# Post-norm attention and FWHT feed-forward layer on eight cores: the down projection as block products, and residual transposes by DMA

### Which function is being tuned?

```python
x = _layernorm(x + attn(x, Wq, bq, Wk, bk, Wv, bv))
# feed-forward, INTER = 8192, SCALE = 64
h = fwht(x * SU_ug) / SCALE
up   = h @ W_up.T   * (Wscale_ug[:INTER] * SCALE)
gate = h @ W_gate.T * (Wscale_ug[INTER:] * SCALE)
h = fwht(silu(gate) * up * SU_dp) / SCALE
h = h @ W_down.T * (Wscale_dp * SCALE)       # 8192 -> 2048
x = _layernorm(x + h)
```

### What does the change do?

Down projection. The 1024 tokens times 2048 columns are cut into eight chunks of 512 tokens by 512 columns (two token halves, four column ranges). Each chunk is one Strassen step over blocks of 256 tokens, 4096 inner elements and 256 columns: seven products instead of eight, each in a PSUM bank of its own, in the order 4, 2, 5, 1, 7, 3, 6. For each chunk eight weight pieces are read, and with each piece TensorE does 7 x 8 matmuls of 256 columns. The weights are passed over once for each token half, so 64 pieces are loaded instead of 32. They are first cast into a bfloat16 scratch tensor in DRAM (17 casts in attention, 15 in the up and gate stage), and loaded from there into seven buffers. VectorE forms the sums of the weight blocks of each piece (`down_sums`), once for each token half the sums of the token blocks (`forms`), and after each chunk combines the seven banks (`combine`), with ScalarE making four copies. The second Hadamard stage of the second half runs in the fourth and fifth chunks, and all its results but a few are now copied out by ScalarE. The final norm of the first four token tiles runs in the sixth and seventh chunks, that of the last four after the last chunk. The column chunks of a tile no longer end one tile after the other.

Attention. For 28 of the 32 head halves the transpose of the residual is a transposing DMA from SBUF to SBUF (`turn`), and the Hadamard stage that reads it is queued 12 steps later. The four matmuls, the PSUM bank and the VectorE copy of each fall away.

```diff
-O_WD = [O_XQ + 8 * K1, O_T2, O_T2 + 8 * K1, O_XQ + 16 * K1, O_XQ, O_T2 + 16 * K1]
-CH_W = [256, 512, 512, 512, 256]
+O_F1W = O_XM
+O_F52 = O_XM + 16 * K1
+O_WP = [O_XQ + 8 * K1, 112 * K1, 120 * K1, O_XQ + 16 * K1, O_XQ, O_T2 + 16 * K1, O_T2 + 24 * K1]
+NWP = len(O_WP)
+O_WSUM = [O_T2, O_T2 + 6 * K1]
...
-LO, PACE = 3, 1.123
+LO, PACE, TURNED = 3, 1.123, 28
 class Queue:
...
-                quick.append((i + 3, 0.3, 4, ("tr", self.steps[i - LO][0])))
+                n = self.steps[i - LO][0]
+                if n < TURNED:
+                    quick.append((i + 12, 1.0, 1, ("f1", n)))
+                else:
+                    quick.append((i + 3, 0.3, 4, ("tr", n)))
...
+EARLY = 12
+P_ORDER = (4, 2, 5, 1, 7, 3, 6)
+BANK_OF = {4: 0, 2: 4, 5: 2, 1: 5, 7: 3, 3: 1, 6: 6}
+CHUNKS = [(p, c) for p in range(2) for c in range(4)]
+def granule_end(q, g):
+    return 14 * q + (g + 1 if g < 7 else 14)
+def piece_end(n):
+    return granule_end(n // 8, n % 8)
+def product_end(q, k):
+    return 14 * q + 8 + k
+def second_slots():
+    first = [(0, 0, k) for k in range(6) for _ in range(2)] + [(0, 0, 6)] + \
+        [(0, g, k) for g in range(1, 7) for k in range(7)]
+    second = [(3, g, k) for g in range(3, 8) for k in range(7)] + \
+        [(4, g, k) for g in range(5) for k in range(7)]
+    at = {}
+    for x in range(EARLY, 64):
+        at.setdefault(first[x - EARLY], []).append(x)
+    for x in range(64, 128):
+        at.setdefault(second[x - 64], []).append(x)
+    return at
+SECOND = second_slots()
+FORMS = {(3, 5): 0, (3, 6): 1, (3, 7): 2, (4, 0): 3, (4, 2): 4, (4, 3): 5, (4, 4): 6, (4, 5): 7}
...
+    scr_wd = nc.dram_tensor("scr_wd", [NPIECE, 128, 4096], BF16, kind="Internal")
...
-                    pe.wait_ge("side_done", side.number["tr", n] + 1)
+                    if n < TURNED:
+                        pe.wait_ge(f"turn{n % 2}", 16 * (n // 2 + 1))
+                    else:
+                        pe.wait_ge("side_done", side.number["tr", n] + 1)
...
+            def bank_free(m, q):
+                copies, adds = 4 * q, 8 * q
+                if m in (4, 5, 1):
+                    pe.wait_ge("c_copy", copies + {4: 2, 5: 3, 1: 4}[m])
+                if m != 4:
+                    pe.wait_ge("c_add", adds + {2: 4, 5: 2, 1: 3, 7: 5, 3: 7, 6: 8}[m])
...
-            def down_mm(c, t, f):
-                bk, lo = acc_of(c, t)
-                k, at = wd_part(c, f)
-                pe.wait_ge(f"wd{k % 6}", 16 * (k // 6 + 1))
-                if f == 0:
-                    sum_free(c, t)
-                return mm(bank(bk, lo, lo + CH_W[c]), bts(t // 4, f, (t % 4) * 128,
-                                                          (t % 4 + 1) * 128),
-                          wd[k][:, at:at + CH_W[c]], f == 0 and lo == 0, f == IC - 1)
...
+            for q in range(8):
+                p = CHUNKS[q][0]
+                for g in range(8):
+                    n = 8 * q + g
+                    w, ws = wp[n % NWP], wps[n % 2]
+                    pe.wait_ge("wd_sums", 3 * (n + 1))
+                    for k, m in enumerate(P_ORDER):
+                        for x in SECOND.get((q, g, k), []):
+                            second(x)
+                        if (q, g, k) == (0, 0, 2):
+                            pe.wait_ge(*second_done(EARLY - 1))
+                            first_stage(NU - 1, 7)
+                        for y in range(64 * p + 8 * g, 64 * p + 8 * g + 8):
+                            pe.wait_ge(*second_done(y))
+                        if m in FORM_STEP:
+                            pe.wait_ge("forms", 3 * (8 * p + g) + FORM_STEP[m])
+                        if g == 0:
+                            product_bank(q, m)
+                        for tp in range(2):
+                            for j in range(4):
+                                at_t = 128 * tp
+                                if m in (3, 7):
+                                    i_ = 4 * g + j + (32 if m == 7 else 0)
+                                    a_ = bts(i_, at_t, at_t + 128)
+                                elif m in (4, 6):
+                                    i_ = 4 * g + j + (32 if m == 4 else 0)
+                                    a_ = bts(i_, 256 + at_t, 384 + at_t)
+                                elif m == 1:
+                                    o_ = (4 * g + j) * 256 + at_t
+                                    a_ = f1w[:, o_:o_ + 128]
+                                else:
+                                    o_ = (4 * g + j) * 512 + 256 * (m == 2) + at_t
+                                    a_ = f52[:, o_:o_ + 128]
+                                if m in (1, 6, 7):
+                                    o_ = {1: 0, 6: 1024, 7: 2048}[m] + j * 256
+                                    b_ = ws[:, o_:o_ + 256]
+                                else:
+                                    o_ = {2: 0, 4: 1024, 3: 2048, 5: 3072}[m] + j * 256
+                                    b_ = w[:, o_:o_ + 256]
+                                inst = mm(bank(BANK_OF[m], 256 * tp, 256 * tp + 256), a_, b_,
+                                          g == 0 and tp == 0 and j == 0, g == 7 and j == 3)
+                        if g == 7:
                             inst.then_inc(sem["down_mark"], 1)
...
+                    if g < 7:
                         inst.then_inc(sem["down_mark"], 1)
...
+            def down_sums(n):
+                w, ws = wp[n % NWP], wps[n % 2]
+                dv.wait_ge(f"wd{n % NWP}", 16 * (n // NWP + 1))
+                if n >= 2:
+                    dv.wait_ge("down_mark", piece_end(n - 2))
+                else:
+                    dv.wait_ge("gate_sum", NU - 2)
+                v.tensor_tensor(ws[:, 1024:3072], w[:, 0:2048], w[:, 2048:4096], ALU.add).then_inc(
+                    sem["wd_sums"], 1)
+                v.tensor_tensor(ws[:, 0:1024], w[:, 0:1024], w[:, 3072:4096], ALU.add).then_inc(
+                    sem["wd_sums"], 1)
+                w4 = w.rearrange("p (a e) -> p a e", a=4)
+                dv.wait_ge("wd_sums", 3 * n + 1)
+                v.tensor_tensor(w4[:, 1:3, :], w4[:, 1:3, :], w4[:, 0:4:3, :],
+                                ALU.subtract).then_inc(sem["wd_sums"], 1)
+            def forms(p, g, which=(0, 1, 2)):
+                for y in range(64 * p + 8 * g, 64 * p + 8 * g + 8):
+                    dv.wait_ge(*second_done(y))
+                if p == 0:
+                    dv.wait_ge("product", 7 * NV)
+                    dv.wait_ge("pair_act", 2 * NV)
+                else:
+                    dv.wait_ge("down_mark", granule_end(3, g))
+                if 0 in which:
+                    o_ = 4 * g * HT
+                    v.tensor_tensor(f52[:, o_:o_ + 4 * HT], bt[0][:, o_:o_ + 4 * HT],
+                                    bt[0][:, o_ + 32 * HT:o_ + 36 * HT], ALU.add).then_inc(
+                        sem["forms"], 1)
+                if 1 in which:
+                    v.tensor_tensor(
+                        f1w.rearrange("p (j t) -> p j t", t=256)[:, 4 * g:4 * g + 4, :],
+                        quarter(0, 0, g), quarter(1, 1, g), ALU.add).then_inc(sem["forms"], 1)
+                if 2 in which:
+                    dv.wait_ge("forms", 3 * (8 * p + g) + 1)
+                    to = two_quarters(256, 32 * HT - 256, g)
+                    v.tensor_tensor(to, to, two_quarters(0, 32 * HT + 256, g),
+                                    ALU.subtract).then_inc(sem["forms"], 1)
...
+            def combine(q):
+                copies, adds = 4 * q, 8 * q
+                halves = [b_.rearrange("p (a l e) -> p a l e", a=2, l=2) for b_ in h2p]
+                c11, c12 = halves[0][:, :, 0, :], halves[0][:, :, 1, :]
+                c21, c22 = halves[1][:, :, 0, :], halves[1][:, :, 1, :]
+                def add_product(dst, m, op, copy, add):
+                    dv.wait_ge("down_mark", product_end(q, P_ORDER.index(m)))
+                    if copy:
+                        dv.wait_ge("c_copy", copies + copy)
+                    if add:
+                        dv.wait_ge("c_add", adds + add)
+                    v.tensor_tensor(dst, dst, bank(BANK_OF[m]).rearrange("p (a e) -> p a e", a=2),
+                                    op).then_inc(sem["c_add"], 1)
+                add_product(c21, 2, ALU.add, 1, 0)
+                add_product(c11, 5, ALU.subtract, 3, 0)
+                add_product(c11, 1, ALU.add, 4, 2)
+                add_product(c22, 2, ALU.subtract, 4, 0)
+                add_product(c11, 7, ALU.add, 0, 3)
+                add_product(c12, 3, ALU.add, 3, 0)
+                add_product(c22, 3, ALU.add, 0, 4)
+                add_product(c22, 6, ALU.add, 0, 7)
+            def scale_pair(q, i):
+                dv.wait_ge(f"wrow{q % 2}", 16 * (q // 2 + 1))
+                dv.wait_ge("c_add", 8 * q + 8)
+                for a in range(2):
+                    inst = v.tensor_tensor(h2[2 * i + a], h2[2 * i + a], wrow[q % 2], ALU.mult)
```

(178 more changed lines are left out.)

414 lines of the change are left out of this document (151 added, 263 removed).

### Where does the old version spend its time?

How to read it: one execution, slowest core, us unless ns; L and a number is a source line. 1 busy time by engine, 2 the same in 40 slices (tenths; PEclk the granted TensorE clock), 3 DMA queues, 4 the chain that set the end, 5 groups by cost and what they waited for, 6 DMA issues and landing times.

```text
span 1924.8 us, 33642 instructions; the slowest of 8 cores (1922.2 to 1924.8 us)
## 1 busy us (share of the span) xinstructions
PE 1886.2 (98%) x11872; PEld 1051.3 (55%) x11872; DVE 962.3 (50%) x1824; ACT 616.3 (32%) x893; POOL 258.5 (13%) x629
## 2 busy tenths in 40 slices
PE   6999999999999999999999999999999999999998
PEld 2688766666665444444444444444447644444467
DVE  0687644444446666666666666666635501103034
ACT  0111288888886122222222222222214300000003
POOL 2000133333332000000000000000001000000001
PEclk9999999999999999999999999999999999999999
DMA  9955623333325366666677666666668774646458
GB/s 151 165 90 88 111 64 88 79 78 78 79 58 97 60 103 106 103 103 102 108 110 110 105 104 102 107 108 106 106 88 192 152 140 88 153 86 153 88 146 270
DMA packets 92147, 212.98 MB, mean 111 GB/s; under 512 B 11920, under 2 KB 51856, under 8 KB 86032
## 3 DMA queue, kind: packets, MB, share of 16 engines
q0 software_dynamic: 34704, 148.55, 45.0%
q1 hardware_dynamic: 57280, 62.27, 14.5%
HBM read 301.12 MB, written 30.93 MB: 173 GB/s over the span
## 4 chain that ended last, share of the span: by engine, by line
PE 95%; DMA 2%; DVE 1%; issue 1%; ACT 1%; POOL 0%; DVEq 0%; SPq 0%; ACTq 0%; POOLq 0%
PE PS L522 95%; DMA AR<-xkv 2%; DMA AR<-wmt 1%; ACT AR L1458 0%; POOL AR L1541 0%; DVE AR L1161 0%; DVE AR L1100 0%; DVE mv L1131 0%; DVE stat L1176 0%; DVE AR L934 0%; ACT AR L1532 0%; DVE rcp L1154 0%; POOL AR L1614 0%; DVE AR L1106 0%; DVE AR L1124 0%
## 5 line engine op out<-in xcount | busy, mean ns | idle before, releaser
L522 PE MATMUL PS<-AR 128*128 128x512 bf16 (+3 forms) x11216 | 1824.8, 321 | 26.3 <-DMA AR<-WkT 15.9
L522 PEld LDWEIGHTS PS<-AR 128*128 128x128 bf16 x11216 | 995.0, 98 | 834.3 <-issue 53.1
L1458 ACT ACTIVATE AR<-PS,negc 128x1024 bf16<-128x1024 f32 (+7 forms) x384 | 323.2, 865 | 90.1 <-PE PS L522 76.5
L1321 DVE TENSOR_TENSOR a_b<-PS,AR 128x512 f32<-128x512 f32 (+1 forms) x16 | 9.5, 621 | 283.0 <-PE PS L522 272.8
L1614 POOL TENSOR_TENSOR AR<-AR,maskb 128x128 bf16<-128x128 bf16 x256 | 112.2, 439 | 189.8 <-ACT AR L1458 167.6
L1253 DVE TENSOR_TENSOR AR<-AR,PS 128x512 f32<-128x512 f32 x58 | 39.9, 687 | 157.1 <-PE PS L522 157.1
L1525 ACT ACT_TABLE_LOAD x1 | 1.3, 1283 | 348.8 <-DVE mv L1385 348.8
L1488 ACT COPY AR<-PS 128x512 f32<-128x512 f32 x58 | 33.7, 580 | 227.4 <-PE PS L522 227.4
L1470 ACT CAST a_b<-PS 128x512 bf16<-128x512 f32 x116 | 62.2, 589 | 88.6 <-PE PS L522 88.6
L1583 POOL DMA_DIRECT2D AR<-WupT x58 | 30.6, 531 | 336.9 <-PE PS L522 336.5
L1583 POOL DMA_DIRECT2D AR<-WgateT x58 | 30.6, 532 | 319.4 <-PE PS L522 305.3
(11 more groups left out here) (128 smaller groups left out, 1067.7 us busy)
## 6 DMA issues: line engine op xcount, KB each, us to landing
AR<-WupT POOLq DMA_DIRECT2D x64, 512.0 KB, 6.7
AR<-WgateT POOLq DMA_DIRECT2D x64, 512.0 KB, 8.5
AR<-WdownP POOLq DMA_DIRECT2D x32, 1024.0 KB, 11.2
AR<-xkv POOLq DMA_DIRECT2D x6, 2048.0 KB, 18.6
AR<-WqT POOLq DMA_DIRECT2D x16, 512.0 KB, 5.8
AR<-xtok SPq DMA_DIRECT2D x16, 512.0 KB, 3.7
scr_h<-AR SPq DMA_DIRECT2D x32, 256.0 KB, 2.4
out<-AR SPq DMA_DIRECT2D x16, 512.0 KB, 5.4
```

Of the source, the lines that this page charges most:

```text
L522: return nc.tensor.matmul(o, lhsT, rhs, start=start, stop=stop, skip_group_check=True)
L1458: a.activation(ebuf[:, :, cs:], sps[:, :, cs:], AF.Exp, bias=negc[:, 0:1], scale=INV_SQRT_D).then_inc(sem["exp"], 1)
```

### How fast was the old version?

| | before |
|---|---|
| median of 3 runs (lowest to highest) | 1926.67 us (1926.51 to 1927.11) |
| span of the profiled execution, slowest core (core 2) | 1924.8 us |
| spans of the eight cores | 1922.2 to 1924.8 us |
| TensorE busy | 1886.2 us, 98% |
| VectorE busy | 962.3 us, 50% |
| ScalarE busy | 616.3 us, 32% |
| GpSimd busy | 258.5 us, 13% |
| share of TensorE in the chain that ended last | 95% |
| mean granted TensorE clock, core 2 | 0.998 |
| DMA over the span | 212.98 MB, mean 111 GB/s |

### What was expected?

The prediction took TensorE to bound the down projection, busy there without a gap. Its terms summed as 1926.7 - 55 - 6 + 6 + 12 = 1884, with perhaps 2 for contention 1886 us, range 1874 to 1905.

### What happened to the run time?

Slower: a run takes 0.86% more time than it did.

| | before | changed |
|---|---|---|
| median of 4 executions each, same chip | 1926.59 us | 1943.74 us |
| ratio to before | 1 | 1.0086, interval 1.0069 to 1.0103 |
| span of the profiled execution, slowest core | 1924.8 us (core 2) | 1944.0 us (core 7) |
| spans of the eight cores | 1922.2 to 1924.8 us | 1911.6 to 1944.0 us |
| TensorE busy | 1886.2 us | 1858.0 us |

The kernel became slower by 0.86%.

What follows compares the result with a forecast made beforehand.

Steps and rivals of the forecast that it cites:

- The matmuls, minus 55 us: Down projection: 3584 narrow matmuls at 381 us replace 1536 wide and 1024 narrow at 436 us, minus 55 us.
- DMA, "1 MB every 6 us, 175 GB/s, uncast: room enough": Down projection: uncast weight pieces need 175 GB/s, uncast traffic had reached 313, so loads were claimed to fit; no time added.
- The forecast's slower rival: Down projection: scratch loads no faster than casting ones, 177 GB/s, stage 455 us instead of 381, total about 1958; slower 0.05.
- The second Hadamard stage "stays at 128 matmuls": Second Hadamard stage: claimed to keep its 128 matmuls, with no term in the sum.
- Chunk ends and token sums, plus 6: Down projection: VectorE additions queue with next sums, about 0.5 us a chunk, 3 more beside token sums, plus 6 us.
- Attention, minus 6: Attention: 112 of 128 transposing matmuls leave TensorE, about 11 us, partly pipelined time, counted as minus 6 us.
- The tail, plus 12: Kernel end: four tiles added, normalised and stored after the last product, some 20 us against 8.7, plus 12 us.
- the 2 us set aside for contention: Whole kernel: contention perhaps takes 2 us, raising the summed 1884 to 1886 us.

### Why was the prediction wrong?

The forecast was 1886 us (1874 to 1905), faster with a chance of 0.93; the kernel took 1943.7, slower by 0.86%. The main cause is the traffic that the change adds. It puts 75 MB more through the DMA engines of the slowest core (287.60 against 212.98 MB); 67 of them are the 32 casts from DRAM to DRAM and 64 weight loads in place of 32. With 57 of the 64 weight loads cut to an eighth, and all waits and instructions kept, the kernel took 0.9937 of the time before (one execution) instead of 1.0086, about 29 us less; with most casts light too, 0.9909.

Step by step, on the slowest core, forecast and measured:

- **The matmuls, minus 55 us: nearly right, and visible only once other waits are gone.** 256-wide products ran at 94 in 10 us, as forecast. With light weight loads the down stage took 434.0 to 436.8 us (473.1 before), and with ScalarE's copies of the second-stage results halved as well 421.9 to 423.8. Without idle time that is 417 us against 470, 53 less, of which 2 are matmuls put ahead of the stage: 51 of the 55.
- **DMA, "1 MB every 6 us, 175 GB/s, uncast: room enough": the step that failed.** An average was set against a peak, and the casts stood in no stage's sum. The weight loads do fit, but other transfers, on which TensorE depends, landed late beside them: the reload of a token block took 26.8 us, a fetch of a tile 6 to 10 us, its store to the output 16.0 and 12.2 us; with light loads the same reload took 8.4 us and the stores 4.0. Slow landing by itself is not new: in the kernel before, the reloads of tokens landed after a median of 26.0 us, and nothing waited for them. Now TensorE halted for 5.9, 6.1 and 4.6 us at the end of the fourth, sixth and seventh chunks. TensorE was idle in the down stage for 23.7 us instead of 5.5 with light loads: 18 us. The forecast's slower rival (weight pieces arriving too late, 1958 us) named DMA, but not this mechanism: the first of VectorE's sums for each weight piece waited for TensorE in 77.7 of their 78.5 us of idle time, not for a piece.
- **The clock, not in the forecast.** After each of these three halts the granted clock stood at 0.5 (1.2 GHz), for about 3, 8 and 8 us: 21 matmuls in 5 us and not 49. Counting busy time times the missing clock over the three places gives about 9 us. Halts and clock together are the 25 to 27 us between the 461.4 us of the stage in the changed kernel and the 434.0 to 436.8 with light loads.
- **The second Hadamard stage "stays at 128 matmuls": its work stayed, its price did not.** Seven product banks leave one bank of PSUM for nearly all its results, where before four took turns. The round of matmul, ScalarE copy (0.59 us) and hand-over is 1.20 us, the work between two of them 1.09. Halving the copies, with light weight loads, took 12 us off the stage: 0.1 us for each of 116 results.
- **Chunk ends and token sums, plus 6: no more than that.** With light weight loads TensorE stood idle for 5.5 us in the down stage, or 8.6 on two cores, against 2.9 before: 3 to 6 us.
- **Attention, minus 6: it was plus 10, for the casts, priced at nothing there, made the transposing DMAs land late.** On the slowest core TensorE halted for them five times, 9.4 us in all; they took 2.5 to 16.0 us to land, median 6.4, and half clock after the longest halt cost about 3 us more. With all casts moved out of attention it ended at 613.2 to 615.2 us on all cores instead of 612.6 to 625.6, with most of them cut to an eighth at 612.3 to 614.1; in both the median landing was 3.3 us and nothing waited for a transpose. So 10 to 12 us on the slowest core are the casts' traffic. Putting the transposes back on TensorE did not help the late cores: two of the four that were read still ended at 623.3 and 625.2 us, with a halt of 3.1 or 4.5 us of unnamed cause. The transposes by DMA by themselves are worth about 2 us: the 112 matmuls did leave TensorE, but attention did not end 6 us earlier. Why not is open; ScalarE was busy for 16 to 18 of each 20 us there in the kernel before and with light casts, but no run isolated it.
- **Up and gate, no change forecast: it was plus 6.8.** Twelve second-stage results instead of three were put before its end, 9 x 0.216 = 1.9 us, and TensorE waited 1.5 us there for the scattered rows (a wait of 1.8 us that stood in the down stage before) and 2.9 us for a copy of an early result, which stood in VectorE's queue behind the first weight sums. These add to 6.3. The 15 casts there cost little: with most casts light the stage still took 833 to 835 us. With 32 casts it was 850 to 863, so the price is not proportional.
- **The tail, plus 12: it was plus 14.** The mechanism and nearly the size held: four tiles followed the last matmul instead of one, 22.8 us against 8.7.

Sum of the misses: 16 for attention, 7 for up and gate, 37 for down, 2 for the tail, less the 2 us set aside for contention: 60 us, from 1884 (the forecast, less the 2 us by which a profiled span lies below the median) to 1944. Of the 37 for down, the halts by late transfers are 18, the clock 9 and the second stage's round 12; the chunk ends took about 3 less than forecast, and 2 us of matmuls moved ahead of the stage. That leaves some 3 us without a name.

One lock stood behind two of the halts: the copies of a chunk from PSUM had to wait until the early final norm had stored its tile from the same buffer. Giving that norm a buffer of its own, with six weight buffers left, brought the ratio from 1.0086 to 1.0030, about 11 us. But TensorE then waited more for VectorE, whose queue held the norm of a tile and stood idle for 6 of the 11 us that the fetch of its rows took. With light weight loads the same lock cost 0.6 us. So the late DMA is the cause, and a lock removed leaves it the next dependency.

One more thing decided the figure: the time is that of the slowest core. In the profiled run of the changed kernel cores 1, 3 and 4 ended at 1911.6 to 1914.9 us, faster than anything before (1922.2 to 1924.8), and their partners 0, 2 and 5 at 1931.3 to 1936.1. Cores 6 and 7 were both late there (1939.6 and 1944.0). In two further executions of the changed kernel (1941.84 and 1941.85 us) one core of each of the four pairs ended 18 to 27 us before its partner, and which one changed from run to run. The mean of the eight spans rose by 4.5 us only (1923.5 to 1928.0), the slowest by 19. The Trainium skill, page HBM Reference, section Specifications (TRN2), states that the two cores of a pair share one HBM domain's bandwidth, about 716 GB/s, and advises measuring DMA-bound changes with both active. The pattern in the spans agrees with a shared resource by pairs; that it is the HBM was not isolated, and the mean rates in the down stage, 223 to 234 GB/s for each core, lie below that page's share of 358.

### What carries over to other kernels?

When a change saves TensorE time by loading weights twice, price each transfer that something waits for at the landing time it has beside the new traffic, above all stores and fetches that must finish before a buffer is written again; an average rate below the peak says nothing about them. Count PSUM banks when a scheme takes seven of eight: what shares the last bank pays a full round of matmul, copy and hand-over for each result, although TensorE looks busy. Price the casts too, in the stage where they run. And ask at each halt what the clock does after it: two of 1.5 us close together were enough here.

### What did the runs show of the hardware?

- After a halt of 6.1 us the granted clock was 0.50 in the next 5 us and 0.72, as a mean, in the 5 after that. Shorter halts did it too, though not always: on core 1 of the changed kernel halts of 1.5 and 1.4 us, 1.0 us apart, were followed by 5 us at 0.50 with 23 matmuls; in the kernel before, single halts of 1.3 and 1.8 us left the clock at 1.00.
- Two cores of a pair do not share the loss evenly. In the profiled run of the changed kernel the ends of attention were 619.8 and 614.9, 620.7 and 615.7, 612.6 and 624.3 us for cores 0 and 1, 2 and 3, 4 and 5; with light casts all eight lay within 1.8 us.
- A matmul whose PSUM bank is still being copied delays its weight load, and the gap shows as "issue" of the weight load (0.20 us), not as a wait of TensorE: in the records the matmuls before it end at 1479.30, after the next one has started at 1479.26.
- A transposing DMA of 128 x 512 bfloat16 landed 2.5 to 16.0 us after its issue on the slowest core of the changed kernel, median 6.4; with the casts of that stage moved away or cut to an eighth the median was 3.3 us.
